# A four-layer graph network: softmax guard, unread TensorE products in the attention, and where semaphores are cleared

## The diff under test

The list of a stage's semaphores is handed to the following stage, whose GpSimd stream clears them at its head; the clearing blocks go, the one at the end of the kernel too. In the softmax the lower bound on the maximum goes, and the lower bound on the sum ahead of the reciprocal is replaced by a multiplication behind it, with 1 where the maximum is above -5e29 and with 0 elsewhere; since that instruction reads the maximum, the next but one chunk waits for it before writing its own. TensorE's stream gets matmuls of 128x128 by 128x512 in fp16 into bank 5 that nothing reads: 2, 3, 3, 3, 3 and 4 of them at six places of each block.

```diff
@@ -87,6 +87,7 @@
 
     def __init__(self, nc, ctx):
         self.nc, self.ctx = nc, ctx
+        self.previous_signals, self.previous_sems = ExitStack(), []
         self.ps = ctx.enter_context(nc.psum_tensor("ps", [P, 8 * 512], F32))
 
     def sb(self, name, shape, dt=F32):
...
@@ -96,15 +97,20 @@
         return self.ctx.enter_context(self.nc.semaphore(name))
 
 
-def scope(nc, ctx):
-
-    held = []
+def clear_previous(m, pool):
+    for s in m.previous_sems:
+        pool.sem_clear(s)
+
+
+def scope(nc, m, ctx):
+
+    held, signals = [], ExitStack()
 
     def sb(name, shape, dt=F32):
         return ctx.enter_context(nc.sbuf_tensor(name, shape, dt))
 
     def sem(name):
-        held.append(ctx.enter_context(nc.semaphore(name)))
+        held.append(signals.enter_context(nc.semaphore(name)))
         return held[-1]
 
     def clear():
...
@@ -114,7 +120,11 @@
                 for s in held:
                     pool.sem_clear(s)
 
-    sem.clear = clear
+    def leave():
+        m.previous_signals.close()
+        m.previous_signals, m.previous_sems = signals, held
+
+    sem.clear, sem.leave = clear, leave
     return sb, sem
 
 
...
@@ -1641,6 +1657,7 @@
 
             @block.gpsimd
             def _(pool):
+                clear_previous(m, pool)
                 for q in range(BLOCKS):
                     for k in range(CHUNKS - 1):
                         v = q * CHUNKS + k
...
@@ -1716,6 +1733,10 @@
                             mm = pe.matmul(bank(k % 2), part[j][:, e, :], pairs[:, e, k * 512:(k + 1) * 512],
                                            start=False, stop=j == 1 and e == EC - 1)
                     mm.then_inc(dense_out, 1)
+
+                def idle_products(n):
+                    for _ in range(n):
+                        pe.matmul(bank(5), w_halves[:, 0, 0, 0:P], pairs[:, 0, 0:512], start=True, stop=True)
 
                 def turn_weights(v):
                     q, k = v // CHUNKS, v % CHUNKS
...
@@ -1805,10 +1826,12 @@
                         pe.wait_ge(log_rows_in, 16)
                     logs(q * CHUNKS)
                     logs(q * CHUNKS + 1)
+                    idle_products(2)
                     pe.wait_ge(by_row_in, q + 1)
                     for e in range(EC):
                         mm = pe.transpose(bank(7)[:, e * P:(e + 1) * P], by_row[:, e * P:(e + 1) * P], eye)
                     mm.then_inc(by_edge_out, 1)
+                    idle_products(3)
                     dense(q * CHUNKS)
                     dense(q * CHUNKS + 1)
                     for k in range(CHUNKS):
...
@@ -1820,9 +1843,13 @@
                         if q + 1 < BLOCKS and k == CHUNKS - 1:
                             pe.wait_ge(less_max, (q + 1) * CHUNKS)
                             queries_values(after)
+                        if k == CHUNKS - 1 or k == CHUNKS - 2:
+                            idle_products(3)
                         if k:
                             turn_weights(q * CHUNKS + k - 1)
+                    idle_products(3)
                     turn_weights(q * CHUNKS + CHUNKS - 1)
+                    idle_products(4)
 
                     pe.wait_ge(w_in, (q + 1) * KEPT)
                     pe.wait_ge(w_rest_in, (q + 1) * 4)
...
@@ -1995,8 +2022,9 @@
                     x, top = soft[k % 4][:, :, :], tops[:, k % 2, :]
                     dense_k = bank(k % 2).rearrange("p (n m) -> p n m", m=N)
                     dve.wait_ge(dense_out, v + 1)
+                    if k > 1:
+                        dve.wait_ge(den_in, v - 1)
                     link(total(top, dense_k, AX, largest))
-                    link(ts(top, top, -BIG / 2, None, ALU.max))
                     if k > 3:
                         dve.wait_ge(turned2, v - 3)
                     tt(x, dense_k, top[:, :, None].broadcast_to([P, NODES, N]), ALU.subtract).then_inc(less_max, 1)
...
@@ -2008,8 +2036,8 @@
                         dve.wait_ge(attn_in, v // CHUNKS * (CHUNKS - 1) + k - 1)
                     dve.wait_ge(exp_in, v + 1)
                     link(total(den, soft[k % 4][:, :, :], AX, ALU.add))
-                    link(ts(den, den, 1e-30, None, ALU.max))
-                    nc.vector.reciprocal(den, den).then_inc(den_in, 1)
+                    link(nc.vector.reciprocal(den, den))
+                    stt(den, tops[:, k % 2, :], -BIG / 2, den, ALU.is_gt, ALU.mult).then_inc(den_in, 1)
 
                 nc.vector.memset(ones[:, :], 1.0).then_inc(ones_in, 1)
                 go(stt(gain[:, 0:1], limits[:, 0:1], 16 * (1 - LEAK), scales[:, 3:4], ALU.mult, ALU.mult))
...
```

More of the change, by code:

```diff
@@ L133, in spectral_basis @@
     with ExitStack() as ctx:
-        sb, sem = scope(nc, ctx)
+        sb, sem = scope(nc, m, ctx)
         at, width = table_slices()
@@ L783, in _ @@
                     link(dve.tensor_copy(m.bd_ut[q, q], ps[q, 1024:1024 + N]))
-        sem.clear()
+        sem.leave()
 G = 4
@@ L1176, in spectral_filter, with _ @@
         with nc.Block() as block:
+            @block.gpsimd
+            def _(pool):
+                clear_previous(m, pool)
             @block.tensor
```

## The program it belongs to

```python
e = einsum('behd,hd->beh', leaky_relu(Qs + Kt, 0.2), a)      # one score per edge and head, 1024 graphs
e = e + log(A0[src, dst] + 1e-8)[None, :, None]
m = segment_max(e_t, src, num_segments=n)                    # over the edges that leave a node
ex = exp(e_t - m[src])
denom = segment_sum(ex, src, num_segments=n)
attn = ex / denom[src]
Y = segment_sum(attn[..., None] * Vt, src, num_segments=n)   # then Y @ W_out.T
...
```

## The kernel as it stood

| what | before |
|---|---|
| median of 3 runs | 2512.13 us (2510.56 to 2514.17) |
| the profiled execution: its own time, its span | 2511.58 us, 2509.8 us |
| TensorE (PE) busy | 2091.6 us, 83% |
| VectorE (DVE) busy | 1612.5 us, 64% |
| ScalarE (ACT) busy | 1076.8 us, 43% |
| GpSimd (POOL) busy | 275.0 us, 11% |
| mean granted TensorE clock | 0.946 |
| start of one chunk's maximum (L1998) to the next one's, middle of the second block | 2.91 us |
| waits of L1729 (transposes of the weights) for L1649 (GpSimd), in the attention | 10.2 us, 6 times |
| waits of L1755 (output products) for L2098 (VectorE) | 4.7 us, 11 times |

### One profiled run, no edit

How to read it: one execution, slowest core, us unless ns; L and a number is a source line. 1 busy time by engine, 2 the same in 40 slices (tenths; PEclk the granted TensorE clock), 3 DMA queues, 4 the chain that set the end, 5 groups by cost and what they waited for, 6 DMA issues and landing times. The chain is left out here.

```text
span 2509.8 us, 36744 instructions
## 1 busy us (share of the span) xinstructions
PE 2091.6 (83%) x12734; PEld 1206.7 (48%) x12734; DVE 1612.5 (64%) x5029; ACT 1076.8 (43%) x1972; POOL 275.0 (11%) x291
## 2 busy tenths in 40 slices
PE   5676223298988598989987998999999999999988
PEld 3444113275634444454545774444446666544446
DVE  5555888876588888677775765665445444444337
ACT  2222101015766355555454445764445544434337
POOL 0000000000066001001010212431110000000000
PEclk9999986599999599999999999999999999999999
DMA  7000000000000000000002232000000000000003
GB/s 256 1 1 1 0 34 34 1 1 1 1 1 1 28 2 1 1 1 1 2 1 68 95 133 87 0 17 0 0 0 34 0 0 0 17 0 0 0 0 135
DMA packets 21399, 60.05 MB, mean 24 GB/s; under 512 B 3923, under 2 KB 13011, under 8 KB 16915
## 3 DMA queue, kind: packets, MB, share of 16 engines
q1 hardware_dynamic: 19158, 50.01, 5.6%
q0 software_dynamic: 2112, 8.39, 1.0%
HBM read 43.69 MB, written 14.71 MB: 23 GB/s over the span
## 5 line engine op out<-in xcount | busy, mean ns | idle before, releaser
L2285 ACT ACTIVATE gate<-ps,lstm_bias,lstm_scale 128x512 f32<-128x512 f32 (+1 forms) x504 | 352.5, 722 | 373.4 <-PE ps L2251 353.1
L2251 PE MATMUL ps<-state,wh 128*128 128x512 f16 (+1 forms) x1728 | 322.4, 346 | 0.0
L2240 PE MATMUL ps<-T,wx 128*128 x1392 | 304.4, 377 | 0.5 <-ACTq L2293 0.5
L2240 PE MATMUL ps<-T,wx_first 128*128 x1632 | 281.8, 330 | 14.1 <-ACTq L2274 9.4
L2251 PEld LDWEIGHTS ps<-state,wh 128*128 128x128 f16 x1728 | 168.8, 98 | 147.8
L2319 DVE TENSOR_TENSOR gate<-gate 128x512 f32<-128x512 f32 (+1 forms) x72 | 43.9, 610 | 293.3 <-ACT gate L2285 285.2
L2240 PEld LDWEIGHTS ps<-T,wx_first 128*128 128x128 f16 x1632 | 156.5, 96 | 136.6 <-issue 21.3
L2240 PEld LDWEIGHTS ps<-T,wx 128*128 128x128 f16 x1392 | 133.1, 96 | 168.6 <-issue 1.0
L2350 POOL COPY T<-state 128x512 f16 (+1 forms) x144 | 121.7, 907 | 791.4 <-DVE state L2334 791.4
L2332 DVE SCALAR_TENSOR_TENSOR gate<-gate 128x512 f32<-128x512 f32 (+1 forms) x144 | 102.1, 709 | 95.1 <-ACT gate L2295 95.1
L2295 ACT ACTIVATE gate<-cell 128x512 f32<-128x512 f32 (+1 forms) x144 | 83.7, 581 | 79.2 <-DVE cell L2317 56.8
(11 more groups left out here) (514 smaller groups left out, 3749.4 us busy)
## 6 DMA issues: line engine op xcount, KB each, us to landing
split_raw<-in_l_split SPq DMA_DIRECT2D x14, 1024.0 KB, 4.9
X<-in_x POOLq DMA_DIRECT2D x4, 2048.0 KB, 24.6
x_turned<-in_x_t SPq DMA_DIRECT2D x4, 2048.0 KB, 16.8
out<-end_done SPq DMA_DIRECT2D x16, 512.0 KB, 2.9
split<-split_halves SPq DMA_DIRECT2D x6, 1024.0 KB, 4.8
wh<-split SPq DMA_DIRECT2D x3, 1024.0 KB, 4.7
wx<-split SPq DMA_DIRECT2D x2, 1024.0 KB, 6.8
l_w<-in_l_w SPq DMA_DIRECT2D x2, 512.0 KB, 10.6
```

Of the source, the lines that this page charges most:

```text
L2240: mm = pe.matmul(bank, w_x[:, a, k, col:col + P], x, start=k == 0 and a + b == 0, stop=t == 0 and k == 1 and a == 1)
L2251: mm = pe.matmul(gate_bank(c, q), w_h[:, a, k, col:col + P], state[last][:, b, k, 0:C], start=False, stop=k == 1 and a == 1)
L2285: ins = nc.scalar.activation(gate[c][q][:, 0:C], ps[:, (c * 4 + q) * 512:(c * 4 + q) * 512 + C], ACT.Tanh if q == 2 else ACT.Sigmoid, bias ...
```

## A guess before measuring

The prediction took idle engines between stages and a never-resting VectorE in the softmax, closely followed by TensorE, as the bounds. It summed 2512 - 18 (boundaries) - 6 (guard), unread products cancelling out, to 2488 us, range 2478 to 2499.

## Timing with the edit

Change in run time: -1.3%.

| what | before | after |
|---|---|---|
| median | 2511.51 us (2510.56 to 2514.17, 4 runs) | 2479.94 us (2477.44 to 2481.38, 4 runs) |
| ratio | | 0.9867, 95% interval 0.9854 to 0.9879 |
| the profiled execution: its own time, its span | 2511.58 us, 2509.8 us | 2481.38 us, 2479.5 us |
| PE, DVE, ACT, POOL busy | 2091.6, 1612.5, 1076.8, 275.0 us | 2099.7, 1601.0, 1076.8, 275.6 us |
| mean granted TensorE clock | 0.946 | 0.937 |

The change made the kernel 1.3% faster, 31.6 us by the medians. The mean granted clock fell from 0.946 to 0.937 although the clock rose where it mattered. It is a mean over the whole span, and in this execution it was 0.54 from 275 to 375 us, where it had been 0.92 and where TensorE works little (19.8 of 100 us). Executions of one kernel differ as much: the mean was 0.928 to 0.948 over seven of the kernel before and 0.937 to 0.955 over the four of the change.

The account below looks back on a forecast made before the run.

Parts of the forecast that it names:

- The boundaries: Between stages: clears cost about 0.07 us each, two barriers about 0.8 us; late clears gain 18 us over all seven places.
- The guard: Softmax chunks: VectorE gains 0.4 us each, TensorE lets through about 0.15 us; over 32 chunks with four blocks' tails, 6 us.
- The unread products: Attention, 18 a block: 2 us gained by keeping TensorE's clock up, cancelled by 2 us of delayed copies.
- The strongest way to slower: In attention waits the clock still falls, unread products cost 5 us a block; boundary gaps are instruction fetching; about 2520 us.

## Afterwards

### Why the prediction was right, and where it was wrong

The prediction was 2488 us in a range of 2478 to 2499, as a gain of 18 us at the stage boundaries, 6 us from the softmax guard, and nothing net from the unread products. Measured were 2479.94 us against 2511.51. The time lay in the range, 2 us from its lower end, and the sign was right, but the forecast gain was 8 us too small, and one of its three terms was wrong in kind. That it still fell in the range is partly luck: by the medians the boundaries gave 6.5 us less than forecast, the guard 4 us more and the unread products 10 us more, so that errors partly cancelled.

**The main cause of the gain** is three parts of about 10 us each, which add up. With the late clears alone the kernel took 2500.2 us; with the moved guard besides 2490.2, or with the unread products besides 2490.0; with all three 2479.9. In the two traces the same total reads as 16.7 us at six boundaries and 16.4 us in the softmax and in the sums phases behind it, in which TensorE forms the sums over neighbours and the output products (395.4 to 379.0 us for all four blocks), less 2.4 us given back in the stage of the two products. That makes 30.7 us, for 30.3 us of span.

**The boundaries, right.** Two gaps of VectorE were laid on a line, 1.34 us behind a stage with 8 semaphores and 4.89 us behind one with 61, which gave 0.07 us a clear and 0.8 us for two meetings of the engines. The traces show 16.7 us gained at six boundaries, for the 18 forecast for seven. The seventh, at the end of the kernel, gave nothing. With an empty block put back behind every stage, and the clears left under the next one, the gaps grew by 0.3 to 0.7 us each and the kernel by 3.4 us by the medians, so the block is cheap and the clears were the cost. By the medians the late clears alone are worth 11.5 us and not 16.7, and that difference is open: their one profiled execution gave 16.5 us and was the fastest of four. In the change itself 2.4 us were given back in the next stage, the two products, 178.6 us long instead of 176.2: the half-clock stretch at its start covered 11.6 us of it where it had covered 4.9. With the empty blocks put back, with the unread products left out and with the late clears alone that stage took 176.2 to 176.3 us, and with the old guard put back 178.0 us. What decides it is not shown.

**The guard, right mechanism, mis-sized.** VectorE was said to gain 0.4 us a chunk and TensorE to let through 0.15. VectorE gained 0.36 us, and nearly all of it came through: its chunk went from 2.91 to 2.55 us and TensorE's from 2.91 to 2.59. With the old guard put back into the change the kernel took 10.0 us longer, and the stretch of all softmax and sums phases 8.4 us longer, against 6 forecast. The step that failed is the reading that TensorE had almost no room because its transposes "end at 1066.71 and the next product starts at 1066.80". The recorded end of a product is not when TensorE can take the next: in the change the next product starts 0.54 us behind the start of the transposes, though these have 0.60 us beside them. By the Trainium skill, "Perfetto Trace Analysis", section "Tensor Engine Instruction (MATMUL, LD_WEIGHTS)", the profiler does not observe that end but computes it, among other things from the size of the instruction. A product that starts 0.06 us before the recorded end of the one ahead of it agrees with that. So of the 0.75 us between the two starts before, 0.2 us was room, where 0.09 had been read. Another 0.1 us was a wait for GpSimd, whose multiplication ended at 1065.99, just before the transposes started at 1066.05, and such a wait moves forward with VectorE: from the first dense product of a chunk to the transposes it was 1.84 us before and 1.73 us after. Together that is the 0.32 us by which TensorE's chunk got shorter. In the change TensorE waits for nobody there, so its 2.59 us are its own limit.

**The unread products, wrong.** They were given 2 us for the clock and charged 2 us for delays. They brought 10.2 us: the change without them took 2490.15 us. Their delays are small: in three of the four blocks it took 0.13 to 0.17 us more with them from the last subtraction to the sums. In the second it took 0.56 us less, since without them the clock was halved there. Their gain comes where none of them stands. Without them the granted clock in the four sums phases (TensorE's sums over neighbours and output products, behind each softmax) was 0.84, 0.91, 0.91 and 0.85, with them 1.00 in each, and the phases took 77.7 us without and 70.3 us with them, the same instructions in both. TensorE is busy for 18.4 of 19.1 us there, so half clock goes straight into the time. So 7.4 of the 10.2 us are the sums phases, and 1.5 us more are the first dense products of the first block, which ran partly at half clock without the unread ones. I had looked at one window in the softmax and not at the phase behind it. In the kernel before, a half-clock stretch of 3.4 us cost 0.3 us where it lay in the tail of a softmax, where TensorE waits for others anyway, and 1.0 to 1.5 us where it lay in a sums phase. Ahead of the falls of the clock TensorE waited longer: in the second block, without the products, 1.11 us for GpSimd and 1.43 us for VectorE's copies before the sums, with them 0.46 and 0.21 us. Which of the 18 products of a block are needed was not tried. In the clock record of these traces every stretch is at full or at half clock (1.00 in the sums phases of the change, 0.50 from 1310 to 1315 us), and nothing between; window means such as 0.91 are a mixture. This agrees with the two states, 2.4 and 1.2 GHz, of which "TensorE: Matmul & The Clock Gate" of the Trainium skill, section "What's actually happening", speaks.

**The strongest way to slower** held that the clock would fall all the same, 5 us a block, and the gaps prove to be instruction fetching, for a time of about 2520 us; its own terms, with the guard's 6 us, add up to 2526. Neither happened: with the products in place no half-clock stretch lay between 864 and 1310 us of the span, so none in the softmax and sums phases (926 to 1305), and the empty blocks cost a sixth of what the boundaries had gained.

### What to carry to other kernels

When a wait of TensorE is filled or lengthened, price the phase behind it by its own rows at full and at half clock; that phase, if TensorE is nearly always busy there, is where the clock is paid for. In a loop that one engine paces, ask whether the next engine really has no room from the distance between starts, not from recorded ends, and whether what it last waited for moves along. And clearing semaphores one by one while all engines stand still is cheap to find, by idle time at two boundaries with different counts, and cheap to hide under the next stage's work.

### What the runs showed of the hardware that was not expected

The operation on 128x8 numbers between the maximum and the subtraction took 0.56 us, while the same kind of operation on the same shape behind the sum took 0.17 us in the same chunk. In the first two chunks of a block, where the maximum followed a subtraction and not a reciprocal, it took 0.17 us there as well, and the maximum 0.69 instead of 0.64. With the operation gone, the subtraction behind the maximum kept its 0.69 us and the maximum itself took 0.69, so only 0.05 of the 0.4 us came back. So most of the 0.36 us a chunk that the guard gave comes from this long form of the operation, and in a loop where it takes 0.17 us the same edit may give little. What these 0.4 us are was not tried.

Work that nobody reads paid for itself: 72 products, some 16 us of TensorE's time by the 0.22 us from the start of one to the next, made the kernel 10 us faster. Their recorded lengths of 0.38 us each overlap.
